# GpSimd's work reordered, a fourth inner buffer set in the expert stage, and loads moved, in a fused audio tower

## The edit

GpSimd splits a chunk's keys first and waits for the values only afterwards; the two norms that it computed ahead of the expert weights now stand between their 4th and 5th and their 9th and 10th pieces. The expert stage has four sets for the activations and gates instead of three (the PSUM banks stay three), and TensorE issues one more up-projection before each down-projection. The constants are loaded after the second batch's inputs instead of ahead of them, and the VectorE waits for them at the 12th quarter; the rows for the last two filter parts of the first batch have buffers of their own, loaded at the start. In the small attention some norm steps get another place, and router steps of the second stage are cut into smaller ones, one tile later.

```diff
 SETS = 3
-GATED = [len([n for n in range(1, NSEQ) if n % SETS == u]) for u in range(SETS)]
+ASETS = 4
+GSETS = 4
+GATED = [[n for n in range(1, NSEQ) if n % GSETS == u] for u in range(GSETS)]
...
-LONG = {("taps", 1): 4, ("stats", 0): 2, ("stats", 1): 3, ("stats", 2): 3}
+LONG = {("taps", 1): 4, ("stats", 0): 2, ("norm", 0): 2, ("stats", 1): 3, ("stats", 2): 2, ("norm", 2): 2}
...
+        xw_more = sb("xw_more", [128, (NW - NBAND) * C])
...
-        ac = [region_c.take(MT) for _ in range(SETS)]
...
-        a_hi = [region_k.take(MT, dtype=F16) for _ in range(SETS)]
-        a_lo = [region_k.take(MT, dtype=F16) for _ in range(SETS)]
+        ac = [region_k.take(MT) for _ in range(ASETS)]
+        a_hi = [region_k.take(MT, dtype=F16) for _ in range(ASETS)]
+        a_lo = [region_k.take(MT, dtype=F16) for _ in range(ASETS)]
...
-        gt = [gates32[:, n * MT:(n + 1) * MT] for n in range(SETS)]
+        region_c.at = 0
+        gt = [region_c.take(MT)] + [gates32[:, n * MT:(n + 1) * MT] for n in range(GSETS - 1)]
...
-        mix_loads = [(mask, "mask"), (ident, "ident"), (tokb, "tok_bias")]
+        mix_loads = [(mask, "mask"), (ident, "ident"), (tokb, "tok_bias"), (bc_sb, "bc")]
...
+            for j in range(NBAND, NW):
+                sp.dma_start(xw_more[j - NBAND], d["xw"][j]).then_inc(s["more_in"], 16)
             for b in range(B):
                 if b:
                     sp.wait_ge(s["y_ready"], 3 * b)
                     sp.dma_start(xt, d["xT"][b]).then_inc(s["x_in"], 16)
+                if b == 1:
+                    for dst, name in const_loads:
+                        sp.dma_start(dst[:], d[name]).then_inc(s["const_in"], 16)
...
-                        sp.wait_ge(s["shared_full"], shared(b, "apply", j - depth)[0])
+                        sp.wait_ge(s["shared_full"], shared(b, "apply" if b else "band", j - depth)[0])
...
-                if b == 0:
-                    for dst, name in const_loads:
-                        sp.dma_start(dst[:], d[name]).then_inc(s["const_in"], 16)
...
@@ GpSimd: split(b, c) @@
-                pool.wait_ge(s_vf[u], 16 * (n // 2 + 1))
-                if n >= 2:
-                    pool.wait_ge(s_vt[u], 32 * (n // 2))
-                elif n == 1:
-                    pool.wait_ge(s["first_ps"], R * NCH + 1)
                 pool.wait_ge(s["ones_ready"], 1)
                 own.link(g.tensor_copy(kh[:, at], kf[u]))
                 g.tensor_tensor(kl[:, at], kf[u], kh[:, at], ALU.subtract).then_inc(s["klo_ready"], 1)
+
+            def split_values(b, c):
+                n = TURN[b, c]
+                u = n % 2
+                pool.wait_ge(s_vf[u], 16 * (n // 2 + 1))
+                if n >= 2:
+                    pool.wait_ge(s_vt[u], 32 * (n // 2))
+                elif n == 1:
+                    pool.wait_ge(s["first_ps"], R * NCH + 1)
                 own.link(g.tensor_copy(vt[u][:, 0], vf[u]))
                 g.tensor_tensor(vt[u][:, 1], vf[u], vt[u][:, 0], ALU.subtract).then_inc(s["v_split"], 1)
...
-            for n in range(2):
-                power_of_variance(3 * B + 2 * (B - 2) + n + 1)
             pool.wait_ge(s["pv_done"], TILES * (B - 1))
             for n in range(3 * NWP):
+                if n in (4, 9):
+                    power_of_variance(3 * B + 2 * (B - 2) + (4, 9).index(n) + 1)
...
@@ VectorE @@
-                v.tensor_tensor(ac[u], sg[u], gated, ALU.mult).then_inc(s["a_ready"], 1)
+                v.tensor_tensor(ac[n % ASETS], sg[u], gated, ALU.mult).then_inc(s["a_ready"], 1)
...
@@ TensorE, expert stage @@
-                sq, u, c = n % NSEQ, n % SETS, n // NSEQ
+                sq, u, c = n % NSEQ, n % ASETS, n // NSEQ
...
-            for n in range(ALLP):
+            for n in range(-1, ALLP):
                 c, m = n // NSEQ, n % NSEQ
-                if n + SETS < ALLP:
-                    up(n + SETS)
+                if n + SETS + 1 < ALLP:
+                    up(n + SETS + 1)
+                if n < 0:
+                    continue
```

More of the change, by code:

```diff
@@ L190 @@
               ("pe", "x", 1, 28, 56), ("act", "x", 1, 29, 59), ("dve", "low", 0, 30, 60), ("dve", "low", 1, 31, 62),
[L191 to L196, removed]
+              ("pe", "logits", 0, 30, 59), ("dve", "logits", 0, 32, 63), ("dve", "less", 0, 33, 65),
+              ("act", "exp", 0, 34, 67), ("dve", "exp", 0, 35, 69), ("dve", "scale", 0, 36, 70),
+              ("dve", "top", 0, 37, 72), ("dve", "top", 1, 38, 74),
+              ("dve", "choose", 0, 39, 77), ("dve", "choose", 1, 40, 79), ("pe", "place", 0, 41, 81),
+              ("dve", "share", 0, 42, 82), ("dve", "share", 1, 43, 83), ("dve", "place", 0, 44, 85),
+              ("dve", "gates", 0, 45, 88), ("pe", "gates", 0, 46, 90), ("act", "gates", 0, 47, 93),
+              ("pe", "gates", 1, 47, 93), ("act", "gates", 1, 48, 96)]
 END_STEPS = [("dve", "sum", 0, 0, 45), ("dve", "sum", 1, 0, 46), ("dve", "stats", 0, 0, 47), ("dve", "stats", 1, 0, 48),
@@ L435, in tower @@
         xw = [region_c.take(C)[0:WIN] for _ in range(2)]
+        xw_more = sb("xw_more", [128, (NW - NBAND) * C])
+        xw_more = [xw_more[0:WIN, n * C:(n + 1) * C] for n in range(NW - NBAND)]
         region_k.at = zz_at
@@ L478, in tower @@
         region_c.at = 0
-        ac = [region_c.take(MT) for _ in range(SETS)]
-        assert region_c.at <= 2 * T
         region_k.at = KSET
@@ L511, in tower @@
         s_tail = sem("tail_in")
-        s_gt = [sem(f"gates_in{u}") for u in range(SETS)]
+        s_gt = [sem(f"gates_in{u}") for u in range(GSETS)]
         s_vt = [sem(f"v_turned{u}") for u in range(2)]
@@ L556, in shared @@
             return SHARED[kind, b, what, k][:2]
-        mix_loads = [(mask, "mask"), (ident, "ident"), (tokb, "tok_bias")]
+        mix_loads = [(mask, "mask"), (ident, "ident"), (tokb, "tok_bias"), (bc_sb, "bc")]
         const_loads = [
             (wq_sb, "WqT"), (wk_sb, "WkT"), (wv_sb, "WvT"), (wo_sb, "Wo"),
-            (w1_sb, "W1"), (fc_sb, "fcT"), (bc_sb, "bc"), (w2_sb, "W2T"), (causal, "causal"),
+            (w1_sb, "W1"), (fc_sb, "fcT"), (w2_sb, "W2T"), (causal, "causal"),
             (before, "before"), (rw_sb, "rwT"),
@@ L585, in _ @@
                     sp.dma_start(xt, d["xT"][b]).then_inc(s["x_in"], 16)
+                if b == 1:
+                    for dst, name in const_loads:
+                        sp.dma_start(dst[:], d[name]).then_inc(s["const_in"], 16)
+                    sp.dma_start(rb_sb[:], d["rb"].rearrange("a e -> (a e)").partition_broadcast(P)).then_inc(s["const_in"], 16)
+                    for n, name in enumerate(row_loads):
+                        sp.dma_start(rows[:, n, :], d[name].partition_broadcast(P)).then_inc(s["const_in"], 16)
                 for j in range(NW):
@@ L592, in _ @@
                     if j >= depth:
-                        sp.wait_ge(s["shared_full"], shared(b, "apply", j - depth)[0])
+                        sp.wait_ge(s["shared_full"], shared(b, "apply" if b else "band", j - depth)[0])
                     u, _ = band_buffer(b, j)
                     sp.dma_start(band[u], band_dram[:, j]).then_inc(s_band[u], 16)
-                    if b or j >= NBAND:
+                    if b:
                         sp.dma_start(xw[u], d["xw"][NW * b + j]).then_inc(s_band[u], 16)
-                if b == 0:
-                    for dst, name in const_loads:
-                        sp.dma_start(dst[:], d[name]).then_inc(s["const_in"], 16)
-                    sp.dma_start(rb_sb[:], d["rb"].rearrange("a e -> (a e)").partition_broadcast(P)).then_inc(s["const_in"], 16)
-                    for n, name in enumerate(row_loads):
-                        sp.dma_start(rows[:, n, :], d[name].partition_broadcast(P)).then_inc(s["const_in"], 16)
             sp.wait_ge(s["y_ready"], 3 * B)
@@ L672, in spread @@
             def spread(c, n):
[L674 to L678, removed]
+                u = n % GSETS
+                if c or n > GSETS:
+                    sp.wait_ge(s["gated_ready"], PAIRS * c + n - GSETS if n > GSETS
+                               else PAIRS * (c - 1) + GATED[u][-1])
+                elif u == 0:
+                    sp.wait_ge(s["pv_done"], TILES * B)
                 for k in range(2):
@@ L689, in _ @@
                     spread(c, n)
-                    if c and n == 8:
+                    if c and n == 12:
                         sp.wait_ge(s["fin_ready"], c)
@@ L702, in _ @@
             for name, n in (("klo_ready", 2), ("mx_free", 1),
-                            ("up_free", SETS), ("down_done", SETS), ("fin_out", 16)):
+                            ("up_free", SETS), ("down_done", ASETS), ("fin_out", 16)):
                 if n:
@@ L794, in split_tail, with split_tail_values @@
                                 ).then_inc(s["klo_ready"], 1)
+            def split_tail_values(b):
                 if b:
@@ L807, in split @@
                 pool.wait_ge(s_kf[u], 16 * (n // 2 + 1))
+                pool.wait_ge(s["ones_ready"], 1)
```

(58 more changed lines are left out.)

2 lines of the change are left out of this document (1 added, 1 removed).

## The computation

```python
# x: (4, 750, 128). Everything runs in one launch, batch after batch
# L0 tok: dynamic depthwise filter of 31 taps, then a convolution of 31 taps 128 -> 512, selu, 512 -> 128
w = softmax(where(valid, (x @ Wl.T + bl).reshape(B, T, 4, 31), -inf))
y = einsum('bthk,btkhd->bthd', w, xg).reshape(B, T, C).transpose(0, 2, 1) + bias[None, :, None]
z = selu((conv_general_dilated(y, Wc, (1,), 'VALID') + bc[None, :, None]).transpose(0, 2, 1))
h = z @ W2.T + b2                                    # (4, 720, 128)
# L0 attn: causal attention over 720 rows, D_INNER = 64, on layernorm(h), residual
# L1 attn: q of 720 rows against 7200 keys and values of each batch
qp, kp, vp = q @ w_qkvs.T, k @ w_qkvs.T, v @ w_qkvs.T
out = softmax(qp @ kp.T / sqrt(128)) @ vp
out = layernorm(out @ fc_w.T + fc_b + q) * gamma + beta
# L1 ffn: 64 experts, top 6 of the softmax of the router's logits, plus 2 shared experts, each of width 64
a = silu(x @ w_gate[e].T) * (x @ w_up[e].T)          # for every expert, weighted by its gate
out = x + sum_e gate[e] * (a @ w_down[e].T) + shared
```

## Baseline

| | before |
|---|---|
| time, median of 3 (lowest to highest) | 1561.85 us (1560.49 to 1564.17) |
| the profiled execution's own time | 1564.24 us |
| its span in the trace | 1562.4 us |
| TensorE busy | 1474.2 us, 94% |
| VectorE busy | 1027.5 us, 66% |
| ScalarE busy | 723.1 us, 46% |
| GpSimd busy | 579.1 us, 37% |
| granted TensorE clock, mean | 0.992 of full speed |

### One profiled run, no edit

How to read it: one execution, slowest core, us unless ns; L and a number is a source line. 1 busy time by engine, 2 the same in 40 slices (tenths; PEclk the granted TensorE clock), 3 DMA queues, 4 the chain that set the end, 5 groups by cost and what they waited for, 6 DMA issues and landing times. The chain is left out here.

```text
span 1562.4 us, 30459 instructions
## 1 busy us (share of the span) xinstructions
PE 1474.2 (94%) x11724; PEld 990.9 (63%) x11724; DVE 1027.5 (66%) x1973; ACT 723.1 (46%) x1272; POOL 579.1 (37%) x632
## 2 busy tenths in 40 slices
PE   2889999999999899999999999999999999999998
PEld 2556765766666677777777777778875444444444
DVE  2844434555566667677877787755647877876766
ACT  1331122122111255566655556557665665555654
POOL 2220001001101467703460237002995664555655
PEclk9999999999999999999999999999999999999999
DMA  8431110110000278803270236000234343344443
GB/s 202 123 108 31 24 34 18 31 34 21 22 21 28 71 157 178 181 5 63 62 163 6 64 62 136 6 20 3 84 90 114 121 140 109 119 137 118 149 129 106
DMA packets 143907, 128.47 MB, mean 82 GB/s; under 512 B 86971, under 2 KB 124307, under 8 KB 142739
## 3 DMA queue, kind: packets, MB, share of 16 engines
q1 hardware_dynamic: 127186, 110.65, 28.4%
q0 software_dynamic: 2272, 12.06, 2.5%
q10 hardware_dynamic: 14304, 3.81, 1.5%
HBM read 106.24 MB, written 5.28 MB: 71 GB/s over the span
## 5 line engine op out<-in xcount | busy, mean ns | idle before, releaser
L993 ACT ACTIVATE region_c<-ps 128x720 f16<-128x720 f32 (+1 forms) x228 | 175.5, 770 | 233.0 <-PE ps L1903 232.9
L859 POOL TENSOR_TENSOR region_k<-region_c,region_k 128x480 f16<-128x480 f32 x198 | 217.0, 1098 | 165.2 <-ACT region_k L1114 164.9
L1355 DVE TENSOR_TENSOR region_c<-ps,region_c 128x720 f16<-128x720 f32 (+1 forms) x228 | 206.1, 904 | 96.6 <-ACT ps L994 94.4
L1731 PE MATMUL ps<-region_k 128*128 128x360 f16 (+1 forms) x752 | 241.6, 321 | 3.7 <-DVE region_k L1184 2.3
L1733 PE MATMUL ps<-region_k 128*128 128x360 f16 (+1 forms) x752 | 240.8, 320 | 0.0
L1732 PE MATMUL ps<-region_k 128*128 128x360 f16 (+1 forms) x752 | 240.6, 320 | 0.0
L1360 DVE TENSOR_REDUCE region_c<-ps 120x1 f32<-120x512 f32 x252 | 173.6, 689 | 74.8 <-PE ps L1868 72.8
L1933 PE MATMUL ps<-region_k,region_c 128*120 128x129 f16 (+1 forms) x1368 | 179.0, 220 | 2.0 <-ACT region_c L993 2.0
L1934 PE MATMUL ps<-region_k,region_c 128*120 128x128 f16 (+1 forms) x1368 | 178.2, 219 | 0.0
L994 ACT ACTIVATE ps<-ps 128x720 f32<-128x720 f32 (+1 forms) x228 | 174.4, 765 | 0.0
L1933 PEld LDWEIGHTS ps<-region_k,region_c 128*120 128x120 f16 (+1 forms) x1368 | 162.7, 133 | 12.4 <-ACT region_c L993 2.5
(11 more groups left out here) (275 smaller groups left out, 2727.9 us busy)
## 6 DMA issues: line engine op xcount, KB each, us to landing
gates<-gates_dram SPq DMA_DIRECT2D x384, 120.0 KB, 2.8
region_c<-in_k SPq DMA_DIRECT2D x56, 256.0 KB, 2.9
region_c<-in_v SPq DMA_DIRECT2D x56, 256.0 KB, 3.2
region_c<-in_WcT POOLq DMA_DIRECT2D x8, 1024.0 KB, 6.4
region_c<-in_experts SPq DMA_DIRECT2D x18, 352.0 KB, 3.0
gates<-band_dram SPq DMA_DIRECT2D x26, 189.0 KB
region_c<-in_k POOLq DMA_DIRECT2D x14, 256.0 KB, 3.0
region_k<-region_c SPq DMA_TRANSPOSE x120, 3.2
```

What stands on the lines that cost most here:

```text
L859: g.tensor_tensor(a_lo[u], ac[u], a_hi[u], ALU.subtract).then_inc(s["a_lo_ready"], 1)
L993: a.activation(halves(p_hi[u][0:parts]), st, ACT.Exp).then_inc(s["p_hi_ready"], 1)
L1355: v.tensor_tensor(halves(p_lo[u][0:parts]), two(2 * u, parts), halves(p_hi[u][0:parts]), ALU.subtract).then_inc(s["lo_ready"], 1)
L1731: mm(o, wh[:, m, j], xh[:, j:j + w], start=(j == 0), stop=False)
```

## A guess before measuring

TensorE, busy 94% of the span, was taken as the bound, so only its waits could be won. Terms of 20.7 us, less 0.7 and 3 us, gave 17 us net: 1545 us, range 1538 to 1553.

## Timing with the edit

The kernel now needs 1.3% less time.

| | before | after |
|---|---|---|
| time, median (lowest to highest) | 1563.01 us (1560.49 to 1565.57), 4 runs | 1541.82 us (1540.86 to 1543.28), 4 runs |
| span of the profiled execution | 1562.4 us | 1539.9 us |

The ratio is 0.9866, with a 95% interval of 0.9842 to 0.9889: 21.2 us faster by the medians, where 17 were forecast, and inside the range of 1538 to 1553 us.

The account below looks back on a forecast made before the run.

Parts of the forecast that it names:

- the fourth set: Expert stage: with four buffers and earlier up-projections, all 8.0 us of waits for GpSimd and 1.0 of VectorE's 2.5 us go.
- the start: Kernel's start: early-loaded rows and constants off the queues win 2.5 of 3.1 us; one more small load costs 0.7 us.
- The split of the keys: Attention: splitting keys without waiting for values wins 4.0 of 6.1 us; VectorE's maxima end part of the same waits.
- The expert weights: Last batch: expert weights no longer wait behind two late norms, which wins all of a 3.2 us wait.
- The small attention's steps: Small attention: norms one position later end part of the transposes' 2.3 and 2.0 us waits for ScalarE, winning 2.0 us.
- The constants: Constants move while the second batch and convolution weights load; neither is waited for long there, so nothing was counted.
- The 3 us given back for waits that turn up elsewhere: Whole kernel: 3 us taken off the summed gain for waits that turn up elsewhere.
- The rival, 1568 us through late convolution weights and shifted attention steps: Three convolution batches: late weights and shifted attention steps open waits as long as those removed, about 1568 us; slower 0.03.

## Afterwards

### Why the prediction was right

The forecast was 17 us less, 1545 us, from the waits of TensorE that the change touches; the measured change was 21.2 us by the medians and 22.5 us by the spans of the traces. The forecast was right in good part by luck: of the 20.7 us that it added up, the terms for the fourth set and for the start, 11.5 us, did not come, and gains that it had no term for made up for them.

- **The main cause: GpSimd's order.** GpSimd runs one list in order, and in the kernel before it stood in front of work that was ready (once for 19.4 us in the attention, until VectorE's statistics for a norm were there). Three moves in that list gave 13.1 us, each shown by putting it back alone: norms of the attention a chunk of keys earlier again lengthened the attention by 4.3 us; keys split only once the values and their transposes are there, by 3.8 us; the two norms ahead of the expert weights cost 3.6 us up to the expert stage and 1.4 us in it. The kernel took 0.9896, 0.9918 and 0.9906 of the time before with one of them undone, and 0.9866 with all; the last two are clear of the whole change by the intervals of their difference (0.0052 and 0.0040, with some 0.003 to either side), the first only by the length of its stage (621.1 to 625.4 us). That the three add up is assumed: no kernel had two of them undone, though the kernel before, with all of them, fits (629.5 us of attention against 621.1).
- **The split of the keys, forecast 4.0 us, gave 3.8.** Right in size and mechanism. What the sum left out was the other move in the same stage, the norms a chunk later (in GpSimd's list `t // 4 == c` became `t // 4 + 1 == c`), which gave 4.3 us. The forecast expected VectorE's maxima to end part of the waits that GpSimd's went out of. Their own waits fell as well, from 5.1 to 3.2 us, and rose again to 4.1 us with the keys' order undone and to 5.0 us with the norms' place undone: late keys had made late maxima.
- **The expert weights, forecast 3.2 us, gave 5.0.** The forecast took the one wait for the weights that GpSimd prepares, and the wait was read rightly. Missing was the clock: in the 5 us behind that wait TensorE's granted clock was 0.50, and 13 matmuls ran, where 30 (some of them smaller) ran in 6 us at the same place in the kernel after. With the norms put back in front, wait and low clock both returned (3.6 us; 0.52 from 1159 to 1164 us). A wait that brings the clock down costs more than its own row.
- **The fourth set, forecast 9.0 us (8.0 and 1.0), gave nothing.** This step failed. The forecast saw that the low part of GpSimd gets one more pair of time, and it does: the wait for it fell from 8.0 to 0.8 us. (It took a pair as about 3.3 us; down-projections follow each other by 1.82 us in the traces.) But the up-projections' three pairs of PSUM banks are released by VectorE's product, and the wait for that rose from 2.5 to 7.0 us. With three sets alone put back, the waits were 5.4 and 2.1 us, the stage took 384.8 us instead of 385.5, and the whole kernel 0.9868 of the time before, against 0.9866. The 6.9 us that the expert stage gained have therefore another source: 1.4 us are the clock after the weights, and 3.9 us lie at the five ends of chunks of 480 rows, at three of which VectorE stands 2.7 us in the kernel before, for TensorE's transposes of the finished output, ahead of the next products; the kernel after has that step a few pairs later. These 3.9 us are read from the traces and were not undone by a run; the rest stays open.
- **The start, forecast 1.8 us faster (2.5 less 0.7), came 4.0 us later in the profile.** This step failed too. The one more small load among the inputs of the first matmul, 128 rows of 16 bytes, was taken at 0.7 us; it landed 6.4 us after its issue, and the first matmul began at 10.0 instead of 6.6 us. With this load moved behind the others the first matmul began at 6.7 us, and the convolution at 45.9 instead of 48.5 us. But the traces of six kernels with the same start have the convolution begin between 45.0 and 48.5 us, 47.0 on average. So of the 4.0 us some 2.5 are a loss against the one trace of the kernel before (44.5 us) and the rest scatter, and that moving the load wins any of it back is not shown. The gain of 2.5 us for the rows loaded early hardly came: the wait there is 1.7 us, now for the band itself, instead of 3.1 us, and the convolution did not start earlier.
- **The small attention's steps, forecast 2.0 us, gave about 4.5.** With the old table of step lengths the convolution stage took 4.5 us more, of which 3.2 us are waits. The 2.3 us of waits at three places ended whole; the 2.0 us at two others stayed.
- **The constants, forecast 0.** Not tried alone. Of the 7.9 us that the convolution stage gained, 3.4 us are left beside the attention's steps. Matmul by matmul, the kernel before loses 2.5 us in the first batch, in a wait for filter rows that is 1.2 us longer and a low clock that lasts 3.4 us longer, and 1.4 us at the stage's end, where its clock falls once more. Whether the moved constants or the moved loads shortened that wait was not tried. VectorE's wait for the last constant, 0.7 us before, cost TensorE nothing that is seen: 30.4 us into the stage both kernels start the same matmul.
- **The 3 us given back for waits that turn up elsewhere** were of the right kind: the waits in front of the up-projections grew by 4.5 us. They cancelled all of one term, where the forecast spread them over all.
- **The rival, 1568 us through late convolution weights and shifted attention steps,** did not come about: no wait of TensorE names those weights in either trace (the 2.3 us in front of the first convolution, in both, end with VectorE's split of the filter's output), and the steps gained. The forecast doesn't say how its 1568 us were worked out.

In sum, from the runs: GpSimd's order 13.1 us and the attention's steps 4.5 us make 17.6 of the 22.5 us. What is left, 4.9 us net, is a start that costs 4.0 us, and 8.9 us won in the convolution and expert stages. For these the traces point to the clock, a shorter wait for filter rows and the ends of the chunks, as told above, but no run shows it.

The late start had a second piece, a VectorE instruction beside GpSimd's addition. VectorE in the kernel after:

```profile
15.74 0.67 DVE L1181 TENSOR_REDUCE region_c<-gates 96x16 f32<-96x496 f32 x1
16.44 2.41 DVE L1182 TENSOR_TENSOR gates<-gates,region_c 96x496 f32<-96x496 f32 x1
18.88 0.67 DVE L1187 TENSOR_REDUCE region_c<-gates 96x16 f32<-96x496 f32 x1
```

And GpSimd at the same time:

```profile
15.99 2.33 POOL L736 TENSOR_TENSOR region_b<-region_c 128x1024 f32<-128x1024 f32 x1 [4.98 <-DMA region_c<-in_WcT]
```

The same VectorE instruction took 0.67 us before; here it ended only after GpSimd's addition had, at 18.3 us. In all six kernels with the late load one such instruction of VectorE took 1.7 to 2.8 us; in the kernel before, and with the load moved, none did before the bands were stored. "SBUF — State Buffer" of the Trainium skill, in "Who interferes with whom", says that a VectorE instruction with two SBUF inputs contends with a GpSimd instruction that reads SBUF, and that this contention is an exclusive lock. By that rule, the trace agrees: the difference of two SBUF operands was held to 2.41 us, while the reduction ahead of it, with one such operand, kept its 0.67 us though the addition had begun.

### What to carry to other kernels

An engine that is 37% busy can still be what the busiest one waits for, if its list puts an instruction that waits for late data ahead of work that is ready: look for long idle rows on it (19, 25 and 92 us here), see how much of that time the work behind them was ready, and move that work in front of them. Before adding a buffer, find what frees the scarcest one upstream: a fourth set behind three pairs of banks only changed the name of the wait here. A small load added to the inputs of the very first instruction can delay it by far more than its issue time (3.4 us here, for 0.4 us of issue), and a wait at the edge of a stage may cost the clock of the next few microseconds as well.

### What the runs showed of the hardware

The load of 128 rows of 16 bytes (2 KB) landed 6.4 us after its issue, while that of 384 KB issued 2.8 us earlier on the same queue took 3.1 us; the one of 128 rows of 4 bytes took 3.5 us. The granted clock fell to 0.50 at the edge of the expert stage in both kernels that had a wait of 3.2 or 3.6 us of TensorE there, and in none of the six others. In the convolution stage it was at that level for 6.8 to 21.0 us of some 480, with the same code; two kernels whose stages differ by 3.5 us (482.3 and 478.8) come to 475.5 and 475.4 us when half of that time is taken off as an estimate. The start of the convolution, which hangs on a chain of loads, was at 45.0 to 48.5 us in six kernels that did the same up to there.
